# Expert loops in pairs of units: wide up products, and one silu, product and split for two units

### What is the reference?

```python
# layer 0: 16 experts of width 256, 4 chosen for each token, and one shared expert
h1 = jnp.einsum('td,eid->tei', xf, w1)
h3 = jnp.einsum('td,eid->tei', xf, w3)
h = jax.nn.silu(h1) * h3
y = jnp.einsum('tei,edi,te->td', h, w2, comb)
z = jax.nn.silu(xf @ ws1.T) * (xf @ ws3.T) @ ws2.T
return (y + z).reshape(Bx, Sx, D)
...
# layer 1: 8 experts of width 1024, 2 chosen for each token
h12 = jnp.einsum('btd,ehd->bteh', x, w12)
h1, h2 = (h12[..., :H], h12[..., H:])
hidden = jax.nn.silu(h1) * h2
expert_out = jnp.einsum('bteh,edh->bted', hidden, w3)
y = jnp.sum(total_probs[..., None] * expert_out, axis=-2)
```

### Which lines change?

Units go through the loop in pairs. The up products of both units of a pair are one product of 512 columns (`pair`), silu, product, turn, copy and subtraction take both units at once, and `sg`, `hf`, `hh_`, `hl` are one buffer of 2 x 128 columns where there were two of 128. The down products stay one for each unit. Weights are waited for by pairs. Where a tile is one pair (first mixture), its rows are turned and its offset read two tiles ahead, and at the step from shared to routed tiles the rows of two tiles are turned after the down products; where it is four, they are turned at the second pair of the tile before. On ScalarE, the count for the next tile is read at the first pair, ahead of the release of the next pair.

```diff
--- before.py
+++ after.py
...
+            M = U // 2
...
-            sg, hf = ([f.take(P) for _ in range(2)] for _ in range(2))
+            sg, hf = f.take(2, P), f.take(2, P)
...
-            hh_, hl = ([r.take(P) for _ in range(2)] for _ in range(2))
+            hh_, hl = r.take(2, P), r.take(2, P)
...
-            START, SHIFT = (U, -1) if plan.shared else (6, 6)
+            START = U if plan.shared else 6
...
+            def rows_at(i, m):
+                ahead = i + 2 if M == 1 else i + 1
+                first = M == 1 and i + 1 < TILES and kind_of(i) == "shared" and kind_of(i + 1) == "routed"
+                if first:
+                    return [0, 1]
+                if m != (0 if M == 1 else 1) or ahead >= TILES or tiles[ahead][0] != "routed":
+                    return []
+                return [tiles[ahead][1]] if M > 1 or kind_of(i) == "routed" else []
+            def kind_of(i):
+                return tiles[i][0]
+            def units_at(n):
+                return [k for k in (range(2 * n, 2 * n + 2) if plan.shared else range(START + 2 * n, START + 2 * n + 2))
+                        if START <= k < R]
...
@@ -1637,26 +1655,29 @@
                     needed = count(0)
                     ready(0, needed)
                     for i, (kind, j) in enumerate(tiles):
-                        for q in range(U):
-                            n = U * i + q
+                        for m in range(M):
+                            n = M * i + m
                             eng.wait_ge(s_h, n + 1)
-                            if n >= 2:
-                                eng.wait_ge(s_hf, n - 1)
-                            act.activation(sg[q % 2], banks[:, HB + q % 2, 0:P], ACT.Silu).then_inc(s_sg, 1)
-                            if q < U - 1:
-                                ready(q + 1, needed)
+                            if n:
+                                eng.wait_ge(s_hf, n)
+                            act.activation(sg, banks[:, HB + n % 2, :].rearrange("p (u k t) -> p u k t", u=2, k=2)[:, :, 0, :],
+                                           ACT.Silu).then_inc(s_sg, 1)
+                            for k in units_at(n):
+                                weights_high(k)
+                            rows = rows_at(i, m)
+                            if plan.shared and 0 in rows:
+                                first_rows()
+                            if m == 0 and i + 1 < TILES:
+                                ahead = count(i + 1)
+                            if m < M - 1:
+                                ready(m + 1, needed)
                             elif i + 1 < TILES:
                                 ready(0, ahead)
-                            if START <= n + SHIFT < R:
-                                weights_high(n + SHIFT)
-                            if q == U - 2 and i + 1 < TILES and tiles[i + 1][0] == "routed":
-                                if plan.shared and tiles[i + 1][1] == 0:
-                                    first_rows()
-                                rows_high(tiles[i + 1][1])
-                            if q == 0 and i:
+                            if m == 0 and i:
                                 keep_y(i - 1)
-                            if q == U - 2 and i + 1 < TILES:
-                                ahead = count(i + 1)
+                            for k in rows:
+                                rows_high(k)
...
@@ -1735,26 +1756,29 @@
                     if not plan.shared:
                         rows_low(0)
                     for i, (kind, j) in enumerate(tiles):
-                        for q in range(U):
-                            n, b = U * i + q, q % 2
+                        for m in range(M):
+                            n = M * i + m
                             eng.wait_ge(s_sg, n + 1)
-                            if n >= 2:
-                                eng.wait_ge(s_ht, n - 1)
-                            dve.tensor_tensor(hf[b], banks[:, HB + b, P:2 * P], sg[b], ALU.mult).then_inc(s_hf, 1)
-                            if q == U - 2 and i + 1 < TILES and tiles[i + 1][0] == "routed":
-                                rows_low(tiles[i + 1][1])
+                            if n:
+                                eng.wait_ge(s_ht, n)
+                            up3 = banks[:, HB + n % 2, :].rearrange("p (u k t) -> p u k t", u=2, k=2)[:, :, 1, :]
+                            dve.tensor_tensor(hf, up3, sg, ALU.mult).then_inc(s_hf, 1)
                             eng.wait_ge(s_ht, n + 1)
-                            if n >= 2:
-                                eng.wait_ge(s_y, U + n - 1)
-                            dve.tensor_copy(hh_[b], banks[:, TB + b, 0:P]).then_inc(s_hh, 1)
+                            if n:
+                                eng.wait_ge(s_y, U + 2 * n)
+                            turned = banks[:, TB, 0:2 * P].rearrange("p (u t) -> p u t", u=2)
+                            dve.tensor_copy(hh_, turned).then_inc(s_hh, 1)
                             eng.wait_ge(s_hh, n + 1)
-                            dve.tensor_tensor(hl[b], banks[:, TB + b, 0:P], hh_[b].bitcast(F32),
-                                              ALU.subtract).then_inc(s_hl, 1)
-                            if q == 0 and i:
+                            dve.tensor_tensor(hl, turned, hh_.bitcast(F32), ALU.subtract).then_inc(s_hl, 1)
+                            for k in rows_at(i, m):
+                                rows_low(k)
+                            if m == 0 and i:
                                 add_shared(i - 1)
-                            if START <= n + SHIFT < R:
-                                weights_low(n + SHIFT)
+                            for k in units_at(n):
+                                weights_low(k)
                     add_shared(TILES - 1)
...
+                        def pair(self, m, low, at):
+                            base, start = self.at[2 * m // plan.group], 2 * m % plan.group * UNIT
+                            two = (weights[:, base + start:base + start + 2 * UNIT] if isinstance(base, int)
+                                   else weights[:, bass.ds(base + start, 2 * UNIT)])
+                            at += low * 3 * D
+                            return two.rearrange("p (u n) -> p u n", u=2)[:, :, at:at + 2 * P]
...
-                    def up(i, q, wt, which):
+                    def up(i, m, wt, which):
                         kind, j = tiles[i]
-                        n = U * i + q
+                        n = M * i + m
                         if 0 in which:
-                            if q == 0 and kind == "routed":
+                            if m == 0 and kind == "routed":
                                 eng.wait_ge(s_xl, j + 1)
                             if n >= 2:
                                 eng.wait_ge(s_hf, n - 1)
@@ -1814,64 +1845,75 @@
                             else:
                                 tok = slice(j * P, (j + 1) * P)
                                 a, b = xh[:, c, tok], xl[:, c, tok]
-                            ins = mm3(banks[:, HB + q % 2, 0:2 * P], a, b, wt.part(q, 0, 2 * P * c, 2 * P),
-                                      wt.part(q, 1, 2 * P * c, 2 * P), c == 0, c == DC - 1)
+                            ins = mm3(banks[:, HB + n % 2, :], a, b, wt.pair(m, 0, 2 * P * c), wt.pair(m, 1, 2 * P * c),
+                                      c == 0, c == DC - 1)
                         if DC - 1 in which:
                             ins.then_inc(s_h, 1)
-                    def turn_h(n, q):
+                    def turn_h(n):
                         eng.wait_ge(s_hf, n + 1)
-                        if n >= 2:
-                            eng.wait_ge(s_hl, n - 1)
-                        pe.transpose(banks[:, TB + q % 2, 0:P], hf[q % 2], ident[:]).then_inc(s_ht, 1)
-                    def down(i, q, wt):
-                        eng.wait_ge(s_hl, U * i + q + 1)
-                        if q == 0 and i >= 2:
+                        if n:
+                            eng.wait_ge(s_hl, n)
+                        for u in range(2):
+                            ins = pe.transpose(banks[:, TB, u * P:(u + 1) * P], hf[:, u, :], ident[:])
+                        ins.then_inc(s_ht, 1)
+                    def down(i, m, wt):
+                        eng.wait_ge(s_hl, M * i + m + 1)
+                        if m == 0 and i >= 2:
                             if tiles[i - 2][0] == "routed":
                                 eng.wait_ge(s_kept, routed_before(i - 1))
                             else:
                                 eng.wait_ge(s_added, shared_before(i - 1))
-                        ins = mm3(banks[:, YB + i % 2, :], hh_[q % 2], hl[q % 2], wt.part(q, 0, 2 * D, D),
-                                  wt.part(q, 1, 2 * D, D), q == 0, q == U - 1)
-                        ins.then_inc(s_y, 1)
-                    wt = Weights(0)
+                        for u in range(2):
```

(69 more changed lines are left out.)

### What did one profiled run look like?

How to read it: one execution, slowest core, us unless ns; L and a number is a source line. 1 busy time by engine, 2 the same in 40 slices (tenths; PEclk the granted TensorE clock), 3 DMA queues, 4 the chain that set the end, 5 groups by cost and what they waited for, 6 DMA issues and landing times. The chain is left out here.

```text
span 2252.5 us, 44598 instructions
## 1 busy us (share of the span) xinstructions
PE 1805.6 (80%) x15646; PEld 1506.8 (67%) x15646; DVE 911.5 (40%) x2100; ACT 615.9 (27%) x1360; POOL 794.1 (35%) x540
## 2 busy tenths in 40 slices
PE   6776898735888884289999999968772799999993
PEld 5445676524777773278888888856552688888883
DVE  5445434463333331623333333335455433333333
ACT  2112433412222220223333333334343211111110
POOL 0004331124468305223333333313103299766302
PEclk8997999867999996699999999976796899999997
DMA  6562010175556325211111111010007355443203
GB/s 247 220 240 80 20 57 1 41 302 211 167 194 210 116 71 154 91 42 39 29 37 37 28 37 28 20 43 6 25 1 287 144 179 180 147 141 124 70 20 122
DMA packets 97195, 237.09 MB, mean 105 GB/s; under 512 B 9712, under 2 KB 26736, under 8 KB 97040
## 3 DMA queue, kind: packets, MB, share of 16 engines
q1 hardware_dynamic: 68768, 172.84, 22.1%
q10 hardware_dynamic: 20592, 36.98, 5.0%
q0 software_dynamic: 7680, 25.17, 3.3%
HBM read 183.58 MB, written 51.38 MB: 104 GB/s over the span
## 5 line engine op out<-in xcount | busy, mean ns | idle before, releaser
L128 PE MATMUL banks<-ra_DE 128*128 128x258 f32 (+2 forms) x912 | 321.0, 353 | 30.5 <-ACT fa_DE L2058 8.4
L128 PE MATMUL banks<-weights_F,rest_r_F 128*128 x920 | 304.5, 331 | 15.3 <-DVE rest_r_F L1752 11.2
L129 PE MATMUL banks<-ra_DE 128*128 128x258 f32 (+2 forms) x912 | 311.0, 342 | 0.0
L130 PE MATMUL banks<-ra_DE 128*128 128x258 f32 (+2 forms) x912 | 310.3, 341 | 0.0
L129 PE MATMUL banks<-weights_F,rest_r_F 128*128 x920 | 282.2, 307 | 0.0
L130 PE MATMUL banks<-weights_F,rest_r_F 128*128 x920 | 280.4, 305 | 0.0
L128 PE MATMUL banks<-weights_C,rest_r_C 128*128 (+1 forms) x486 | 172.0, 354 | 59.5 <-issue 32.5
L128 PEld LDWEIGHTS banks<-ra_DE 128*128 128x128 f32 (+1 forms) x912 | 177.1, 195 | 63.4 <-ACT fa_DE L2058 14.8
L128 PEld LDWEIGHTS banks<-weights_F,rest_r_F 128*128 128x128 f32 x920 | 174.6, 190 | 50.6 <-issue 39.4
L130 PEld LDWEIGHTS banks<-ra_DE 128*128 128x128 f32 (+1 forms) x912 | 178.0, 195 | 19.3
L129 PEld LDWEIGHTS banks<-ra_DE 128*128 128x128 f32 (+1 forms) x912 | 178.2, 196 | 16.2
(11 more groups left out here) (460 smaller groups left out, 3606.4 us busy)
## 6 DMA issues: line engine op xcount, KB each, us to landing
rest_F<-in_L_units SPq DMA_DIRECT2D x52, 768.0 KB, 4.4
rest_C<-in_L_units SPq DMA_DIRECT2D x30, 768.0 KB
fa_DE<-in_ctxT SPq DMA_DIRECT2D x32, 514.0 KB, 4.0
e_sorted<-temps_C SPq DMA_DIRECT2D x1, 12032.0 KB, 38.3
rest_C<-e_sorted ACTq DMA_DIRECT2D x47, 256.0 KB, 2.7
ea_y_scratch<-rest_C ACTq DMA_DIRECT2D x47, 256.0 KB, 2.4
tail_F<-in_L_units SPq DMA_DIRECT2D x12, 768.0 KB, 21.9
fa_AB<-in_ctxT SPq DMA_DIRECT2D x16, 514.0 KB, 9.6
```

The costliest lines, as they stand in the source:

```text
L128: pe.matmul(psum, lh, rh, start=first, stop=False)
L129: pe.matmul(psum, lh, rl, start=False, stop=False)
L130: return pe.matmul(psum, ll, rh, start=False, stop=last)
```

### How long did it take before?

| | us |
|---|---|
| median of 3 runs (2219.28 to 2225.76) | 2224.11 |
| profiled execution, span | 2252.5 |
| TensorE busy in the span | 1805.6 (80%) |
| VectorE, ScalarE, GpSimd busy | 911.5, 615.9, 794.1 |
| first mixture, rows of the first to those of the last routed tile turned | 544.0 to 835.0 |
| second mixture, first to last product | 1759.4 to 2218.0 |

### Faster or slower?

New time over old: 0.9566, so faster.

| | before | after |
|---|---|---|
| median us (lowest to highest) | 2221.7 (2218.98 to 2225.76), 4 runs | 2122.07 (2119.31 to 2125.66), 4 runs |
| ratio, 95% interval | | 0.9566 [0.955, 0.9581] |

The account below looks back on a forecast made before the run. TensorE was taken to bound both expert loops. Gains of 47 us (first stage) and 29 us (last stage) made 76, less about 6: 2224 - 70 = 2154 us, 8 times in 10 between 2125 and 2190.

Parts of the forecast that it names:

- TensorE sets the end, and pauses are the gain: Both expert loops: TensorE bounds them, and the gain comes from hiding its pauses, mostly after down products.
- Halving their number saves nothing by itself.: Up products: one 512-column product costs what two 256-column ones do, so fewer of them gain nothing.
- The pause put down to silu and its release: After each down product: silu and its release of the next unit run beside only three down products (0.7 us).
- the remainder of 0.27 us a unit: Last stage: what 2.49 us a unit leaves beyond products and turn, mostly the pause after each down product.
- First mixture, 1.0 us a tile, 47 us: First stage: 47 routed tiles fall from 6.2 to 5.2 us each, a gain of 47 us.
- the columns' 4.8 us: First stage: a routed tile's time by columns, 2 x 2.12 + 0.2 for h + 0.35 for its rows.
- Second mixture, 29 us: Last stage: a unit falls from 2.49 to about 2.33 us, 184 x 0.16 = 29 us.
- the release of weights would cap the gain: Last stage: more than 29 us is doubtful, since experts of two tiles run at GpSimd's pace of splitting weights.
- the allowance for coarser starts, ends and waits: Both stages: about 6 us taken off the summed gain for coarser starts and ends and waits on GpSimd.
- The strongest way to slower: Single-buffered, doubled silu, product and split show by 0.8 us at each of 147 pairs: about 2265 us; slower 0.05.

### Why was the prediction right in direction and 32 us too high?

**The main cause.** TensorE bounds both expert loops, and in the loop of single units it stood still at two places; most of the 100 us are these pauses. First, VectorE split the next rows (0.69 us, after 1.17 us of idling for ScalarE's half) ahead of the split of h on which the down products wait: 0.73 us in each routed tile of the first mixture and 0.7 us in each tile of the second. Second, TensorE's sequencer read the next tile's weight offset behind the down products, just ahead of its use: 0.53 us a tile in the first mixture, and two reads of 0.33 us a tile in the second. With 47 tiles that is 34 and 25 us in the first mixture, where a routed tile fell from 6.19 to 4.83 us and 64.5 us came in all; in the second, with 22 tiles that have a tile behind them, it is 15 and 15 us, where 30.3 us came.

Runs of the kernel before show both without any pair: with only the rows' split moved behind that of h and the rows turned earlier, the time was 2156.5 us, 62.4 us less than before on the same chip; with only the first mixture's offset read moved, 2189.09 us, 29.8 us less; with both, and the release ahead of the silu, 2154.25 us, 64.7 us less. So about two thirds of the gain is to be had by order alone. Pairs hide the split of h, since 9 wide products stand between its turn and the down products: with pairs and VectorE's old order the kernel took 2128.5 us, 6.4 us over the changed one, where single times of the two overlap. The offset read, which the change also moved ahead of the down products, costs nothing visible there; no run has pairs with the read in its old place.

**TensorE sets the end, and pauses are the gain.** Right. With pairs but up products of 256 columns the kernel took 2145.9 us, 73 us less than before on the same chip, so about three quarters of the gain do not need the wide product.

**"Halving their number saves nothing by itself."** Wrong: the kernel with narrow products in pairs was 24 us over the changed one (2145.9 against 2122.07 us; 19 us between the two traces). Two narrow products take 0.238 us and, made in pairs, 0.242 us, a wide one 0.233 us; the prediction took 0.118 and 0.235, which leaves no difference. Twelve wide products in place of 24 are 0.11 us a pair, 16 us over 147 pairs. The Trainium skill, "TensorE: Matmul & The Clock Gate", section "Wait — 56ns, not 53.3ns?", has a fixed cost of about 2.5 ns for each product on top of its columns. The traces agree in sign and are somewhat larger: 5 to 9 ns for one product less.

**The pause put down to silu and its release.** This step failed. The prediction took the remainder of 0.27 us a unit for a pause after each unit's down products, ended by silu and the release of the next unit. Releasing the next unit ahead of the silu changed the second mixture from 439.3 to 438.3 us. In that mixture the pause stands behind the down products of two units in eight only, the two at which TensorE reads an offset for the next tile; in the first mixture, moving that read ahead of the down products took the pause away. These are the sequencer's steps (duration in ns three times, then the start) at the pause that the prediction went by, where the last down product begins at 1952.06 us and the next product at 1952.51:

```profile
L1792 PEldq TENSOR_LOAD <-rest_F x1: 302/302/302, 1951.7 to 1951.7; - x1
L1792 PEldq FUSED_REGOPS  x1: 151/151/151, 1952.0 to 1952.0; - x1
L1792 PEldq SEQ_ASSERT  x1: 18/18/18, 1952.2 to 1952.2; - x1
```

The row that the prediction read says only "issue", which names no cause. The other pause of that mixture, the split of h behind that of the rows (0.69 us), stands at one unit in eight, and the prediction gave it no term.

**First mixture, 1.0 us a tile, 47 us.** Mis-sized: 1.36 us a tile, 64.5 us. That the next tile's offset is read in the pause and that nine wide products hide the split of h was right. The prediction left 0.4 us a tile exposed beyond the columns' 4.8 us; the measured tile is 4.83 us, with nothing exposed.

**Second mixture, 29 us.** 30.3 us came, by another sum, so that the closeness is luck: some 15 us from the split of h (0.69 us x 22), 15 us from the two offset reads (0.33 us each x 22) and 12 us from width (0.13 us x 92 pairs), less 10 us of new waits, as TensorE's wait for released weights rose from 0.3 to 10.4 us. These shares are read from the distances by place; no run moves the reads of this mixture alone. That the release of weights would cap the gain was right.

**The range.** The measured 2122.07 us is 32 us under the forecast of 2154 and 3 us under the low end of 2125. Of the 32 us, 17 are the first mixture's mis-sized tile, 6 the allowance for coarser starts, ends and waits (the new waits are already in the second mixture's 30.3 us), and 2 the median of before (2221.7 us over four runs, where the prediction started from 2224). The strongest way to slower, a chain of single buffers and double-sized operations, did not show. Two things in VectorE's rows fit that: an operation on 2 x 128 columns takes 0.42 us, not 2 x 0.29, and the split of h ends 1.0 us ahead of the first down product. The Trainium skill, "VectorE: DVE Perf Modes", section "The TRN2 errata — SBUF-src ops pay a fixed extra latency per instruction", tells of a fixed cost per instruction that larger operands spread; 0.29 and 0.42 us agree that twice the elements cost less than twice the time, though these operations read PSUM.

### What carries over to other kernels?

When a bound engine pauses once per loop turn, list the mean distance between its instructions by their place in the loop; each pause then has an address, and one-edit runs can price it. In this kernel an operation that nothing needed yet (the split of the next rows, 0.69 us) stood in its queue ahead of one that the bound engine waited for, and cost 0.7 us a tile: put such work behind what the bound engine waits for next. Pauses overlap, so their prices do not add: moving the offset read alone gave 29.8 us, moving the rows' split alone 62.4 us, both together 64.7 us. With single units the read still cost 0.37 us a tile of the first mixture in that last run; with pairs it cost 0.05 us among narrow products and nothing visible among wide ones.

### What was not expected of the hardware?

A value load by TensorE's sequencer delays products even when it is read a tile ahead of its use: in the loop of single units with every other pause gone it still cost 0.27 + 0.10 us a tile, placed ahead of the down products. Among 512-column products it cost nothing visible, and among 256-column products in pairs 0.02 + 0.03 us. Its own duration does not tell this cost: the median was 0.30 us where it cost 0.37 us, 0.69 us in the narrow pairs where it cost 0.05 us, and, behind the down products of the kernel before, 0.55 us in the first mixture (0.53 us of pause) and 0.30 us in the second (0.33 us). Why the pairs hide it is not shown.

In the first trace of the kernel before, the last product of the first mixture began 50.2 us after the first gather (901.03 and 850.83 us), in the second 13.3 us after it (851.6 and 838.3 us), while GpSimd issued 32 gathers. ScalarE's silus in the first:

```profile
865.13 0.28 ACT L1645 ACTIVATE rest_C<-banks 128x128 f32<-128x128 f32 x1 [8.34 <-DMA fa_AB<-in_L_xattn_WqT]
895.26 0.28 ACT L1645 ACTIVATE rest_C<-banks 128x128 f32<-128x128 f32 x1 [29.85 <-DMA fa_AB<-in_L_xattn_WqT]
```

The transfer named had long been done, so the row does not tell what held ScalarE for 29.85 us. The second trace of the same kernel does not show it, and its cause stays open.
